# A fused four-stage transformer block: the mixture's weights loaded into the places of their low parts, which GpSimd makes there

### What is the reference?

```python
x = x + tanh(g_xattn[0]) * attention(layernorm(x), ctx, wq, wk, wv, wo)   # keys and values: [ctx, own rows]
x = x + tanh(g_ffn[0]) * ternary_ffn(layernorm(x), w1, w3, w2)             # weights rounded to -s, 0, s
x = x + tanh(g_xattn[1]) * wkv(w, u, layernorm(x), ctx)                    # recurrence over the sequence
x = x + tanh(g_ffn[1]) * mixture(layernorm(x), router, shared and 8 experts, top 2)

def ternary_quant(w):
    s = mean(abs(w)); return clip(round(w / s), -1, 1) * s
def mixture(x, router_w, s_gate, s_up, s_down, w_gate, w_up, w_down):
    shared = (silu(x @ s_gate) * (x @ s_up)) @ s_down
    probs = softmax(x @ router_w); combine = top-2 of probs, others 0
    y = einsum('enf,efd->end', silu(einsum('nd,edf->enf', x, w_gate)) * einsum('nd,edf->enf', x, w_up), w_down)
    return shared + einsum('ne,end->nd', combine, y)
```

### What was edited?

The raw gate, up and down weights load straight into the memory of `gate_l`, `up_l` and `down_l` (a tensor allocated and released ahead of each takes the same place), and GpSimd subtracts the high part there in place: down in the first turn, gate in two halves at the end of the first and in the second, up in two halves in the second. Their loads no longer wait for the ternary weights, and the second block's rows load ahead of them. In the first turn the normalisation for z0 goes ahead of the context's copies on ScalarE, z0's transposes ahead of the fused product on TensorE, `wv`'s split behind z0's, the maxima ahead of the second ternary weight, and the third ternary weight behind the statistics; six filler matmuls go.

```diff
         gate_h = sb("gate_h", [P, KH, MC, P], F32R)
+        with nc.sbuf_tensor("gate_raw", [P, MC * D], F32) as gate_raw:
+            pass
         gate_l = sb("gate_l", [P, KH, MC, P], F32R)
         up_h = sb("up_h", [P, KH, MC, P], F32R)
+        with nc.sbuf_tensor("up_raw", [P, MC * D], F32) as up_raw:
+            pass
         up_l = sb("up_l", [P, KH, MC, P], F32R)
         down_h = sb("down_h", [P, MC, D], F32R)
+        with nc.sbuf_tensor("down_raw", [P, MC * D], F32) as down_raw:
+            pass
         down_l = sb("down_l", [P, MC, D], F32R)
...
         comb_sb = late[:, 2 * NT * D:].rearrange("p (a n) -> p a n", a=2)
-        assert 2 * TOK == NT * D and MC * D <= 3 * NT * D
+        assert 2 * TOK == NT * D
         zm_h = sb("zm_h", [P, KH, TOK], F32R)
...
             sem("abs_set"), sem("abs_w2_set"), sem("abs_all"), sem("tern_chain"), sem("tern_set"))
-        pads_set, high_set, low_set = sem("pads_set"), sem("high_set"), sem("low_set")
+        pads_set, high_set, low_set, mix_low_set = sem("pads_set"), sem("high_set"), sem("low_set"), sem("mix_low_set")
         tail_in = sem("tail_in")
...
         raw2 = wk[:, n_qkv + n13:n_qkv + n13 + n2].rearrange("p (c e) -> p c e", c=HC)
-        raw_gate, raw_up = (wk[:, n_qkv + n * MW:n_qkv + (n + 1) * MW] for n in range(2))
-        raw_down = late[:, 0:MW]
-        wo = late[:, MW:MW + KH * D].rearrange("p (k e) -> p k e", k=KH)
-        assert MW + KH * D <= 3 * NT * D and MW <= n13 and n_qkv + 2 * MW <= KH * 7 * wide
+        raw_gate, raw_up, raw_down = gate_raw[:, :], up_raw[:, :], down_raw[:, :]
+        wo = late[:, 2 * NT * D:2 * NT * D + KH * D].rearrange("p (k e) -> p k e", k=KH)
 
...
 
-        SPLITS = {name: n + 1 for n, name in enumerate(("wq", "wk", "wv", "wo", "down", "gate", "up"))}
+        SPLITS = {name: n + 1 for n, name in enumerate(("wq", "wk", "wv", "wo"))}
+        HIGHS = {**SPLITS, "down": 5, "gate": 6, "up": 7}
         flat4 = "p k c f -> p (k c f)"
...
                 sp.dma_start(route_w[:, :, 0:E], router.rearrange("(k p) e -> p k e", p=P)).then_inc(route_in, 16)
+                sp.wait_ge(abs_w2_set, 1)
+                sp.dma_start(raw2[HALF:HALF + HR, HC - 1], w2T[full:HID]).then_inc(tail_in, 16)
+                sp.dma_start(attention_rows(Turn(1, NB, True)), x_rows[1]).then_inc(x_in, 16)
                 down = raw_down.rearrange("p (c e) -> p c e", c=MC)
...
                 sp.dma_start(down[:, SC:MC], e_down.rearrange("e f d -> f e d")).then_inc(down_in, 16)
-                sp.wait_ge(abs_w2_set, 1)
-                sp.dma_start(raw2[HALF:HALF + HR, HC - 1], w2T[full:HID]).then_inc(tail_in, 16)
-                for n, (raw, shared, expert, s) in enumerate(((raw_gate, s_gate, e_gate, gate_in), (raw_up, s_up, e_up, up_in))):
-                    sp.wait_ge(tern_set, n + 2)
+                for raw, shared, expert, s in ((raw_gate, s_gate, e_gate, gate_in), (raw_up, s_up, e_up, up_in)):
                     four = raw.rearrange("p (k c f) -> p k c f", k=KH, c=MC)
...
                     attention_weights()
-                if t.second:
-                    sp.wait_ge(low_set, SPLITS["down"])
-                    sp.dma_start(attention_rows(t), x_rows[t.i]).then_inc(x_in, 16)
                 if t.on["A"]:
...
                 if t.fixed and t.i == LAG["M"]:
-                    weights_split("up")
+                    pe.wait_ge(mix_low_set, 5)
                 m_up(0)
...
                 m_down(1)
+                z_T(t, "A", "z0T", za_row, 1)
                 if first:
...
                     keep_clock(4)
-                z_T(t, "A", "z0T", za_row, 1)
                 m_up(4)
                 m_down(2)
-                if first:
-                    keep_clock(6)
                 q_and_k(t)
...
                 m_chunk(0)
+                if first:
+                    normalise(t, "A", 1, xa, za_row, rstd_a, shift_a)
                 context_T(t)
...
                     key_weights(t)
-                normalise(t, "A", 1, xa, za_row, rstd_a, shift_a)
-                if first:
-                    high("wv")
+                if not first:
+                    normalise(t, "A", 1, xa, za_row, rstd_a, shift_a)
                 m_chunk(3)
...
                 if first:
+                    high("wv")
                     context_high(t)
...
 
+            def low_weights(name, half=None):
+
+                raw, high_part, low_part = parts[name]
+                cols = slice(0, MW) if half is None else slice(half * MW // 2, (half + 1) * MW // 2)
+                pool.wait_ge(high_set, HIGHS[name])
+                nc.gpsimd.tensor_tensor(low_part[:, cols], raw[:, cols], high_part.bitcast(F32)[:, cols], ALU.subtract).then_inc(mix_low_set, 1)
+
             def low_hidden(t, chunk):
...
                 row_factors(t, "A", 2, mv_a, nmean_a, var_a, rstd_a, shift_a)
+                if t.fixed and t.i == 0:
+                    low_weights("down")
                 m_weigh(6)
...
                     low_hidden(t, ("A", c))
+                if t.fixed and t.i == 0:
+                    low_weights("gate", 0)
 
...
                 context_low(t)
+                low_weights("gate", 1)
                 for h in range(KH):
                     weigh_inputs(t, h)
+                for half in range(2):
+                    low_weights("up", half)
                 row_factors(t, "A", 2, mv_a, nmean_a, var_a, rstd_a, shift_a)
...
             def scan_slots():
-                dve.wait_ge(low_set, SPLITS["up"])
                 for h in range(KH):
...
                 if first:
-                    for name in ("wq", "wk", "wv"):
+                    for name in ("wq", "wk"):
                         low(name)
...
                 if first:
+                    low("wv")
                     low("wo")
...
                     ternary_scales()
-                    ternary_weights(0, 1)
+                    ternary_weights(0)
                 row_max(t)
+                if first:
+                    ternary_weights(1)
                 m_gate(5)
...
                     gate_gains()
-                    ternary_weights(2)
                 if w:
...
                 if first:
+                    ternary_weights(2)
                     dve.wait_ge(shift_done["A"], t.count("A", 2, 2))
...
                 low_parts(t, "A", "z1T", za_h, za_l, za_h_set, KH, 2 * KH)
-                if first:
-                    low("down")
                 if w:
...
                 if first:
-                    low("gate")
                     gate(t, ("A", 2))
...
                 if first:
-                    low("up")
                     scan_slots()
...
```

### Where does the old version spend its time?

How to read it: one execution, slowest core, us unless ns; L and a number is a source line. 1 busy time by engine, 2 the same in 40 slices (tenths; PEclk the granted TensorE clock), 3 DMA queues, 4 the chain that set the end, 5 groups by cost and what they waited for, 6 DMA issues and landing times.

```text
span 733.7 us, 13037 instructions
## 1 busy us (share of the span) xinstructions
PE 699.6 (95%) x4548; PEld 597.3 (81%) x4548; DVE 526.0 (72%) x983; ACT 372.6 (51%) x710; POOL 354.3 (48%) x362
## 2 busy tenths in 40 slices
PE   7898889999999999999999999999999999998996
PEld 6786777788878888888878888888878888787785
DVE  3878397785777678885787678886777668798432
ACT  5557524654467535754457544754457544623331
POOL 3005303473537355473637455472646455285354
PEclk9999999999999999999999999999999999999999
DMA  8141000110112011110012011110012010021111
GB/s 292 34 125 56 1 29 1 60 44 15 29 59 88 14 44 59 57 46 14 29 57 86 15 43 57 44 57 14 29 57 79 22 38 34 14 60 44 59 63 52
DMA packets 31875, 37.04 MB, mean 50 GB/s; under 512 B 2958, under 2 KB 23140, under 8 KB 31844
## 3 DMA queue, kind: packets, MB, share of 16 engines
q1 hardware_dynamic: 31844, 36.63, 15.9%
HBM read 32.30 MB, written 4.33 MB: 50 GB/s over the span
## 4 chain that ended last, share of the span: by engine, by line
PE 69%; DVE 7%; POOL 4%; issue 3%; ACT 1%; POOLq 0%; DVEq 0%; ACTq 0%
PE gate_ps L504 18%; PE sums L504 17%; PE up_ps L504 16%; PE transit L504 9%; PE transit L496 3%; POOL hid_l L1211 2%; POOL act_sb L1220 2%; PE transit L593 2%; PE transit L613 2%; PE transit L637 1%; DVE wk L1498 1%; DVE act_sb L1463 1%; ACT hid_h L994 1%; DVE act_sb L1465 1%; PE transit L624 1%
## 5 line engine op out<-in xcount | busy, mean ns | idle before, releaser
L1211 POOL TENSOR_TENSOR hid_l<-act_sb,hid_h 128x512 fp32r<-128x512 f32 x120 | 163.9, 1365 | 182.5 <-ACT hid_h L994 182.5
L1463 DVE SCALAR_TENSOR_TENSOR act_sb<-act_sb,gate_ps 128x512 f32<-128x512 f32 (+1 forms) x128 | 86.6, 677 | 110.6 <-ACT act_sb L976 110.6
L994 ACT ACTIVATE hid_h<-act_sb 128x512 fp32r<-128x512 f32 (+1 forms) x128 | 80.5, 629 | 99.8 <-POOL act_sb L1220 80.7
L1220 POOL TENSOR_TENSOR act_sb<-act_sb,late 128x512 f32<-128x512 f32 x64 | 94.8, 1481 | 56.2 <-DVE act_sb L1465 53.5
L504 PE MATMUL sums<-down_h,hid_h 128*128 128x256 f32 x320 | 91.4, 286 | 3.8 <-POOL hid_l L1211 3.8
L504 PE MATMUL sums<-down_h,hid_l 128*128 128x256 f32 x320 | 90.2, 282 | 0.0
L504 PE MATMUL sums<-down_l,hid_h 128*128 128x256 f32 x320 | 90.2, 282 | 0.0
L1465 DVE TENSOR_TENSOR act_sb<-act_sb,up_ps 128x512 f32<-128x512 f32 x120 | 82.4, 687 | 4.1
L976 ACT ACTIVATE act_sb<-gate_ps 128x512 f32<-128x512 f32 x80 | 47.3, 591 | 72.5 <-PE up_ps L504 61.2
L504 PEld LDWEIGHTS sums<-down_h,hid_h 128*128 128x128 f32 x320 | 60.6, 189 | 8.4 <-issue 5.5
L504 PEld LDWEIGHTS sums<-down_l,hid_h 128*128 128x128 f32 x320 | 60.8, 190 | 2.0
(11 more groups left out here) (209 smaller groups left out, 1714.0 us busy)
## 6 DMA issues: line engine op xcount, KB each, us to landing
late<-combine_rows SPq DMA_DIRECT2D x64, 256.0 KB, 3.1
ctx_tok<-in_ctx SPq DMA_DIRECT2D x8, 512.0 KB, 4.0
xa<-in_x SPq DMA_DIRECT2D x7, 512.0 KB, 3.4
out_x<-late SPq DMA_DIRECT2D x7, 512.0 KB, 3.2
wk<-in_L_ffn_w SPq DMA_DIRECT2D x2, 682.0 KB
late<-in_L_ffn_w_down SPq DMA_DIRECT2D x1, 1024.0 KB, 7.0
wk<-in_L_ffn_w_gate SPq DMA_DIRECT2D x2, 512.0 KB, 4.6
wk<-in_L_ffn_w_up SPq DMA_DIRECT2D x2, 512.0 KB, 4.8
```

Of the source, the lines that this page charges most:

```text
L994: nc.scalar.activation(hid_h[0:n, pos], act_sb[0:n, pos], ACT.Copy).then_inc(hid_h_set, 1)
L1211: nc.gpsimd.tensor_tensor(hid_l[:, pos], act_sb[:, pos], hid_h[:, pos].bitcast(F32), ALU.subtract).then_inc(hid_l_set, 1)
L1220: nc.gpsimd.tensor_tensor(act_sb[:, pos], act_sb[:, pos], comb_sb[:, pos], ALU.mult).then_inc(weighted, 1)
L1463: nc.vector.scalar_tensor_tensor(mine, mine, 1.0, gate_ps[pos][0:hidden_rows(chunk)], ALU.add, ALU.mult).then_inc(gated_one, 1)
```

### How long did it take before?

| | |
|---|---|
| median of 3 runs | 734.9 us |
| profiled execution, its own time | 735.49 us |
| its span | 733.7 us |
| PE busy | 699.6 us (95%) |
| PE weight loads busy | 597.3 us (81%) |
| VectorE (DVE) busy | 526.0 us (72%) |
| ScalarE (ACT) busy | 372.6 us (51%) |
| GpSimd (POOL) busy | 354.3 us (48%) |
| PE busy from 0 to 150 us, filler matmuls (L472) among it | 130.9 us |
| filler matmuls, 246 of them, before 130 us | 34.4 us |

### Did it help?

New time over old: 1.0111, so slower.

The kernel after takes 742.48 us (median of 6 runs, 740.57 to 744.59), against 734.79 us for the kernel before (732.98 to 735.96): a ratio of 1.0111, with a 95% interval of 1.0087 to 1.0135. It is slower by 7.7 us; forecast were 733.3 us, at most 736.0, and a gain.

What follows compares the result with a forecast made beforehand. It took TensorE to bound most of the span (699.6 of 733.7 us busy), with the change acting on the first two turns. First turn 2.8 us shorter, second 1.2 us longer: 734.9 - 2.8 + 1.2 = 733.3 us, range 730.5 to 736.0.

Steps and rivals of the forecast that it cites:

- The low parts of down and gate lie in GpSimd's gaps: Both turns: GpSimd needs about 6.5 us for each 2560-column tensor; down's and gate's subtractions fit where it is otherwise idle.
- 1 us for the crowding ahead of z1's low parts: First turn: 1 us taken off the gain, as third ternary weight, decay's rows and down's low part crowd together.
- The two engines slow each other in proportion: Second turn, VectorE's scans beside up's subtraction on GpSimd: some 2.5 us of overlap costs VectorE about 1.2 us.
- Maxima ahead of the second ternary weight: First turn: maxima began at 33.64 us behind that weight, though the scores were there about 1.7 us earlier.
- z0 (the normalised rows for the attention) earlier: First turn: normalisation ahead of the context's copies on ScalarE can begin about 2 us earlier, of which 1.5 us counted.
- Up's low part off VectorE is worth 0.8 us: First turn: of three low parts leaving VectorE, only up's delays anything, the tail's gate, by about 0.8 us.
- The case for the other side (737 us): GpSimd and VectorE sharing memory stretches second-turn scans and sums by 3 us, decay's rows by 2 us; chance of slower 0.13.

### Why was the prediction wrong?

The prediction forecast 733.3 us, a slight gain; 742.48 us were measured, 7.7 us more than before. **The main cause is that the down weights' subtraction (2560 columns, one GpSimd instruction of 5.60 us) ran at the moment when VectorE had to make the rows of the recurrence's decay, two operations of 128x512, and VectorE stood still until it ended: 6.20 us instead of 0.88.** With the down weights' low part alone put back on VectorE the kernel took 736.18 us, 6.3 us less; with all three put back, 732.59 us.

- *The low parts of down and gate lie in GpSimd's gaps, so that gate's costs nothing and down's only a part of 1 us for crowding.* This is the step that failed. They did lie in gaps of GpSimd, but a gap on one engine says nothing of what the other does in it. In the same stretch VectorE had the decay's rows (beside down) and the low part of the ternary stage's last 64 hidden rows (beside gate: 2.06 us instead of 0.69). Of the 5.3 us that the decay's rows lost, 1.4 us were taken up by a wait for ScalarE that VectorE had anyway. The rest reached the low parts of z1, the normalised rows that the ternary stage starts from: 1.0 us early at the decay's rows, the kernel was 2.8 us late there. TensorE, after 4.15 us of idling, came back at a granted clock of 0.66 and lost another 1.4 us on the first product (57.31 - 53.08 = 4.2 us late at the first tanh).
- *1 us for the crowding ahead of z1's low parts.* The place was right and the size wrong: the term measured 5.3 us in the decay's rows. GpSimd's last small operation for z1's normalisation lost 1.6 us more (1.79 us instead of 0.20) behind the moved third ternary weight on VectorE; that loss is the reordering's, and stays with the low parts back on VectorE (1.79 us there too).
- *The two engines slow each other in proportion, some 1.2 us in the second turn.* The prediction took a scan of 2.27 us beside GpSimd and 1.24 us alone as a rate. It was a queue, and the trace of the kernel before shows it once GpSimd's pair of instructions beside that scan (86.35 to 88.62 us) is taken apart:

```profile
86.33 1.20 POOL L1198 TENSOR_TENSOR wk<-wk,vw 128x512 f32<-128x512 f32 x1 [4.92 <-ACT wk L959]
87.48 2.13 POOL L1198 TENSOR_TENSOR wk<-wk,vw 128x512 f32<-128x512 f32 x1
```

The first took its 1.20 us, the scan ended 1.09 us after it, and the second, the same work as the first, ended 0.99 us after the scan. The kernel before shows it in the first turn as well: a GpSimd subtraction of 512 columns, 1.30 us otherwise, took 2.37 us (68.55 to 70.92 us) where it began inside the up weights' subtraction on VectorE (66.59 to 69.79 us). After the change a scan that started as a GpSimd instruction ended took 1.23 us, and a multiplication of four numbers a partition took 2.02 us because the next GpSimd instruction was still running; the attention's addition came 1.8 us later for it. The same subtractions cut into instructions of 256 columns took 734.7 us for the whole kernel instead of 742.48, which a sharing in proportion can't explain.
- The Trainium skill, SBUF — State Buffer, section "Who interferes with whom", states this: GpSimd and VectorE have one pair of ports in common, "an exclusive lock"; a VectorE instruction in a two-port mode, or with two SBUF inputs against a GpSimd instruction that reads SBUF, contends for it, and the one that issued second waits for the whole of the other. The traces agree: blocked were VectorE operations on two SBUF tensors (the scan, the low part of the last 64 rows) and operations on one SBUF tensor with a scalar, back into SBUF (the decay's rows, the gain); the third ternary weight, with two SBUF inputs and issued first, blocked GpSimd instead. The mode of an instruction stands in no trace. z1's low parts, with one input in PSUM, took 1.27 us for two in the midst of GpSimd's pieces, as without them.
- *Maxima ahead of the second ternary weight.* Right: before, the scores ended at 31.5 us (29.51 + 1.99) and the maxima began 2.1 us later; after, they begin 0.04 us after the scores. The prediction counted 1.7 us.
- *z0 (the normalised rows for the attention) earlier, counted as 1.5 us.* Wrong. z0's low parts end 1.7 us earlier (14.99 against 16.70 us), but the queries start at 17.14 us against 16.75, because the fused product of weights now stands between, and took 3.14 us at the lower clock instead of 1.89. Halfway the queries then wait 0.60 us for ScalarE, and the scores start 1.3 us later than before (30.82 against 29.51 us). With the low parts on VectorE, the new order takes 732.59 us and the old one 732.27 us: no difference.
- *Up's low part off VectorE is worth 0.8 us ahead of the last 64 hidden rows.* Their gate did begin close behind its tanh, but the block right behind took 1.4 us. From the first tanh to the recurrence's statistics the delay grew by 0.4 us only (4.23 to 4.66 us), so some 0.9 us came back on the way; which of the moved low parts brought it was not tried.
- The case for the other side (737 us) had the decay's rows and the second turn as its places; it took 2 us for what measured 5.3 and 3 us for what measured 1.8, and named neither the last 64 hidden rows nor the clock.

So the prediction had the first turn 2.8 us shorter and the second 1.2 us longer; the traces have the kernel after 4.7 us late at the recurrence's first statistics and 1.8 us more at the attention's addition. Without the move to GpSimd the rest of the change is a gain of 2.2 us (732.59 against 734.75 us). How much of it each of the earlier loads, the maxima and the third ternary weight brings was not tried; z0's order is not what brings it. The 9.9 us between 742.48 and 732.59 are not all blocking: 1.5 us of the 9.2 us between the two traces were there at the maxima, ahead of any moved subtraction, and most of them were the slow fused product, which other executions with that order did not have.

### What carries over to other kernels?

Before work goes to an "idle" GpSimd, lay VectorE's list of the same stretch beside it: each VectorE instruction with two SBUF inputs, or one of a tensor with a scalar from SBUF to SBUF, may wait for the rest of the GpSimd instruction, however small it is itself (0.23 us became 2.02 here). Keep such GpSimd instructions short where VectorE is on the path: 256 columns instead of 2560 or 1280 gave back 7.8 of the 9.9 us that the move cost here. And a slowed instruction in a profile is to be read by where it ends: if it ends with, or its own length after, an instruction of another engine, it most likely waited, and the price goes by that engine's instruction length, not by a rate. Cutting that instruction up tests it.

### What did the runs show of the hardware beyond that?

- The profile books the blocked time as busy: two operations of together 0.88 us show as 6.20 us busy with no idle ahead of them. So VectorE's busy sum hardly changed (526.0 to 525.6 us) while 9.2 us of work left it.
- Cutting costs GpSimd time, its own waits for VectorE included: ten pieces of 256 columns took 7.72 us beside VectorE against 5.60 us for one of 2560, and up's 10.65 us against 6.75 us for two of 1280.
- One late step of 4 us cost a further 1.4 us in TensorE's clock, in spite of the filler matmuls: they are a fixed number, had ended at 49.5 us, and TensorE idled 4.15 us behind them. With 1.00 us of idling, in the kernel with the pieces, the same product ran at full clock (0.39 us a matmul). The Trainium skill, TensorE: Matmul & The Clock Gate, section "Part 1: The HAM clock gate", has the two levels, 1.2 GHz after idling and 2.4 GHz when busy; the granted clock of 0.66 in that stretch, and 1.00 in the next, agrees.
